# Low passes one split group late, GpSimd's groups at the layer heads, and one split tile made whole

**Profile.** How to read it: one execution, slowest core, us unless ns; L and a number is a source line. 1 busy time by engine, 2 the same in 40 slices (tenths; PEclk the granted TensorE clock), 3 DMA queues, 4 the chain that set the end, 5 groups by cost and what they waited for, 6 DMA issues and landing times.

```text
span 2450.1 us, 32788 instructions
## 1 busy us (share of the span) xinstructions
PE 2354.8 (96%) x8000; PEld 1498.7 (61%) x8000; DVE 2285.2 (93%) x2306; ACT 1345.9 (55%) x1598; POOL 2001.8 (82%) x1284
## 2 busy tenths in 40 slices
PE   1699999999999999999999999999999999999999
PEld 0366666666666666666666666666666666666655
DVE  2699999999999999999999999999999999999983
ACT  2355555555555555555555555555555555555552
POOL 3688888888888888888888888888888888888640
PEclk9899999999999999999999999999999999999999
DMA  8877778778778777877777788787777877877710
GB/s 176 166 210 220 178 207 220 203 186 219 220 175 220 210 198 191 219 220 174 218 214 197 192 216 220 174 219 216 195 194 216 218 175 210 226 188 201 205 56 1
DMA packets 403699, 475.43 MB, mean 194 GB/s; under 512 B 171393, under 2 KB 180609, under 8 KB 403409
## 3 DMA queue, kind: packets, MB, share of 16 engines
q1 hardware_dynamic: 304338, 310.69, 51.8%
q10 hardware_dynamic: 78864, 159.39, 20.6%
q0 software_dynamic: 20480, 5.15, 1.8%
HBM read 465.41 MB, written 9.71 MB: 194 GB/s over the span
## 4 chain that ended last, share of the span: by engine, by line
POOL 64%; issue 22%; PE 9%; DMA 2%; POOLq 1%; SPq 1%; ACT 1%; DVE 0%; DVEq 0%; ACTq 0%
POOL low L510 45%; POOL rows L480 19%; PE z L681 6%; DMA xb<-x_rows 1%; POOL index L469 1%; SPq L386 0%; DMA x_rows<-rows 0%; DMA rows<-table,index 0%; POOLq L322 0%; PE x L759 0%; ACT high L832 0%; DVE prod_pool L565 0%; PE z L778 0%; PE prod_dve L759 0%; PE z L780 0%
## 5 line engine op out<-in xcount | busy, mean ns | idle before, releaser
L510 POOL TENSOR_TENSOR low<-prod_pool,high 128x1024 fp32r<-128x1024 f32 (+1 forms) x576 | 1376.1, 2389 | 252.8 <-ACT high L832 243.6
L681 PE MATMUL z<-prod_whole,w_whole 128*128 128x512 f32 (+2 forms) x2304 | 1077.7, 594 | 53.5 <-DVE prod_whole L565 53.5
L681 PE MATMUL z<-high,w_high 128*128 128x512 f32 (+1 forms) x1856 | 940.0, 506 | 15.5 <-ACT high L832 15.4
L832 ACT ACTIVATE high<-prod_pool 128x1024 fp32r<-128x1024 f32 (+1 forms) x576 | 609.7, 1059 | 401.5 <-DVE prod_pool L565 380.9
L681 PE MATMUL z<-high,w_low 128*128 128x512 f32 (+1 forms) x1856 | 733.9, 395 | 0.0
L480 POOL DMA_INDIRECT rows<-table,index x640 | 611.4, 955 | 114.5 <-issue 89.2
L832 ACT ACTIVATE high<-prod_dve 128x1024 fp32r<-128x1024 f32 (+2 forms) x448 | 377.7, 843 | 561.9 <-DVE prod_dve L565 547.8
L681 PEld LDWEIGHTS z<-prod_whole,w_whole 128*128 128x128 f32 (+2 forms) x2304 | 437.1, 190 | 407.1 <-issue 361.5
L565 DVE TENSOR_TENSOR prod_whole<-xh,x 128x1024 f32<-128x1024 f32 (+1 forms) x512 | 583.3, 1150 | 50.7 <-ACT x L810 35.5
L565 DVE TENSOR_TENSOR prod_pool<-xh,x 128x1024 f32<-128x1024 f32 x512 | 621.7, 1214 | 3.9 <-POOL low L510 3.9
L681 PE MATMUL z<-low,w_high 128*128 128x512 f32 (+1 forms) x1728 | 557.0, 401 | 22.7 <-POOL low L510 22.7
(11 more groups left out here) (59 smaller groups left out, 405.1 us busy)
## 6 DMA issues: line engine op xcount, KB each, us to landing
xh<-x_rows SPq DMA_DIRECT2D x63, 2560.0 KB
xh<-x_rows ACTq DMA_DIRECT2D x63, 2432.0 KB
xb<-x_rows SPq DMA_DIRECT2D x128, 546.0 KB
xb<-x_rows SPq DMA_DIRECT2D x64, 468.0 KB
xa<-x_rows SPq DMA_DIRECT2D x192, 78.0 KB
rows<-table,index POOLq DMA_INDIRECT x640
xh<-x_rows SPq DMA_DIRECT2D x64, 128.0 KB
x_rows<-rows SPq DMA_DIRECT2D x256, 20.0 KB
```

The lines of the kernel that those rows point to most:

```text
L510: pool.tensor_tensor(low[0:g.rows, g.split_slot, 0:n, :], prod_pool[0:g.rows, g.slot, 0:n, :], high[0:g.rows, g.split_slot, 0:n, :].bitcas ...
L681: return pe.matmul(z[stage][:, :], weights[0:g.rows, table[stage, g.tiles[i]], :], src[0:g.rows, i, :], start=g.begins_layer and first, st ...
L832: act.activation(high[0:g.rows, g.split_slot, 0:n, :], src[0:g.rows, 0:n, :], ACT.Copy).then_inc(high_ready, 1)
```

**Old kernel.**

- median of 3 runs: 2449.73 us (2449.11 to 2450.12)
- profiled execution: 2451.98 us, span 2450.1 us
- PE (TensorE matmul) busy: 2354.8 us, 96%
- DVE (VectorE) busy: 2285.2 us, 93%
- POOL (GpSimd) busy: 2001.8 us, 82%
- ACT (ScalarE) busy: 1345.9 us, 55%
- granted TensorE clock, mean: 0.994

**Task.**

```python
e = jnp.stack([tbl_0[ids[:, 0]], ...], axis=1)          # (2048, 39, 16)
x0 = xk = inputs                                         # e
for idx, (W, b) in enumerate(params):                    # w0: 39x39x128, w1, w2: 39x64x128
    z = jnp.einsum('bhd,bkd,hks->bsd', x0, xk, W) + b[None, :, None]
    z = jax.nn.relu(z)
    if idx != n_layers - 1:
        half = z.shape[1] // 2
        xk = z[:, :half, :]
        direct.append(z[:, half:, :])
    else:
        direct.append(z)
logit = jnp.sum(jnp.concatenate(direct, axis=1), axis=-1)
...
h = jnp.concatenate([z, dense_ctx], axis=1)
h = jnp.maximum(h @ W_top1 + b_top1, 0.0)
h = jnp.maximum(h @ W_top2 + b_top2, 0.0)
y = h @ W_top3
```

**Patch.** The list of groups is new. GpSimd's groups stand at the head of layers 1 and 2. A split single tile of layer 1 (VectorE's) is gone: layer 1 has seven whole tiles where it had six, and twelve fully split ones where it had thirteen, and ends in a whole single. The number of groups, of products and of GpSimd's low parts per chunk is as before. TensorE no longer takes a split group's low passes right behind its high passes: they come behind the high passes of the next split group, or ahead of a half tile or of the layer's last group. Since groups are then finished in another order than they are made, each carries a count `used`, and all that wait for a buffer to be free wait for that.

```diff
 GROUPS = {
-    0: [(WHOLE, 6, 1), (BY_DVE, 0, 2), (BY_POOL, 2, 2), (WHOLE, 4, 2)],
-    1: [(WHOLE, 0, 2), (BY_DVE, 2, 1), (BY_POOL, 3, 2), (WHOLE, 5, 2), (BY_DVE, 7, 2), (BY_POOL, 9, 2),
-        (BY_DVE, HALF_TILE, 1), (BY_POOL, 11, 2), (WHOLE, 13, 2), (BY_DVE, 15, 2), (BY_POOL, 17, 2)],
-    2: [(WHOLE, 0, 2), (BY_POOL, 2, 2), (WHOLE, 4, 1), (BY_DVE, 5, 2), (BY_POOL, 7, 2), (WHOLE, 9, 2),
-        (BY_POOL, 11, 2), (WHOLE, 13, 2), (BY_DVE, HALF_TILE, 1), (BY_POOL, 15, 2), (WHOLE, 17, 2)],
+    0: [(WHOLE, 6, 1), (BY_POOL, 0, 2), (BY_DVE, 2, 2), (WHOLE, 4, 2)],
+    1: [(BY_POOL, 0, 2), (WHOLE, 2, 2), (BY_DVE, 4, 2), (BY_POOL, 6, 2), (WHOLE, 8, 2),
+        (BY_DVE, HALF_TILE, 1), (BY_POOL, 10, 2), (BY_POOL, 12, 2), (WHOLE, 14, 2), (BY_DVE, 16, 2),
+        (WHOLE, 18, 1)],
+    2: [(BY_POOL, 0, 2), (WHOLE, 2, 2), (WHOLE, 4, 2), (BY_POOL, 6, 2), (WHOLE, 8, 2), (BY_DVE, 10, 2),
+        (BY_POOL, 12, 2), (WHOLE, 14, 1), (BY_DVE, HALF_TILE, 1), (BY_POOL, 15, 2), (WHOLE, 17, 2)],
 }
...
+def in_order_of_use(groups):
+    behind = None
+    for g in groups:
+        late = g.split and not g.half
+        if behind and (late or g.half or g.ends_layer):
+            yield behind
+            behind = None
+        if late and not g.ends_layer:
+            behind = g
+        else:
+            yield g
+    assert not behind
...
+        begun = counts["all"]
+        stages[stage, c] = [Group(stage, c, g, counts, users) for g in range(len(GROUPS[stage]))]
+        for i, g in enumerate(in_order_of_use(stages[stage, c])):
+            g.used = begun + i + 1
...
                     if g.kind == WHOLE:
                         into = prod_whole[:, g.slot, :, :]
                         if g.before:
-                            wait_count(dve, products_used, c, g, g.before.n + 1, "all")
+                            wait_count(dve, products_used, c, g, g.before.used, "all")
...
+                behind = None
                 for g in groups(stage, c):
+                    late = g.split and not g.half
+                    if late:
+                        high_passes(g)
+                    if behind and (late or g.half or g.ends_layer):
+                        low_passes(behind)
+                        behind = None
                     if g.kind == WHOLE:
+                        whole_passes(g)
                     elif g.half:
+                        half_passes(g)
+                    elif g.ends_layer:
+                        low_passes(g)
                     else:
-                        wait_count(pe, high_ready, c, g, g.k + 1, "split")
-                        highs = high[:, g.split_slot, :, :]
-                        lows = low[:, g.split_slot, :, :]
-                        for i in every:
-                            mm(w_high, SPLIT_TILE, highs, i, i == 0)
-                            mm(w_low, SPLIT_TILE, highs, i)
-
-                        wait_count(pe, made, c, g, g.of_kind + 1, g.kind)
-                        for i in every:
-                            done = mm(w_high, SPLIT_TILE, lows, i, last=i == every[-1])
-                    done.then_inc(products_used, 1)
+                        behind = g
...
                 if g.split_before:
-                    wait_count(act, products_used, c, g, g.split_before.n + 1, "all")
+                    wait_count(act, products_used, c, g, g.split_before.used, "all")
```

More of the change, by code:

```diff
@@ L105, in __init__ @@
         self.split = self.kind != WHOLE
+        self.used = None
         self.n = counts["all"]
@@ L129, in plan @@
         order += [(1, c)] + [(0, c + 1)] * (c + 1 < CHUNKS) + [(2, c)]
-    return {(stage, c): [Group(stage, c, g, counts, users) for g in range(len(GROUPS[stage]))]
-            for stage, c in order}
+    stages = {}
+    for stage, c in order:
+        begun = counts["all"]
+        stages[stage, c] = [Group(stage, c, g, counts, users) for g in range(len(GROUPS[stage]))]
+        for i, g in enumerate(in_order_of_use(stages[stage, c])):
+            g.used = begun + i + 1
+    return stages
 PLAN = plan()
@@ L255, in tower @@
         LAST_SPLITS = [g for g in PLAN[2, CHUNKS - 1] if g.split]
-        WT2_FREE = 1 + max(g.n for g in LAST_SPLITS if SPLIT_TILE[2, g.tiles[0]] < wt2_end)
-        INPUTS_FREE = 1 + max(g.n for g in LAST_SPLITS
-                              if g.split_slot == 0 or SPLIT_TILE[2, g.tiles[0]] < ctx_end)
+        WT2_FREE = max(g.used for g in LAST_SPLITS if SPLIT_TILE[2, g.tiles[0]] < wt2_end)
+        INPUTS_FREE = max(g.used for g in LAST_SPLITS
+                          if g.split_slot == 0 or SPLIT_TILE[2, g.tiles[0]] < ctx_end)
         z = [bank(f"z{i}") for i in range(3)]
@@ L678, in contract, with mm @@
                     pe.wait_ge(relu_done[stage], (1 if stage == 2 else 3) * c.n)
-                for g in groups(stage, c):
[L680 to L687, removed]
+                def mm(g, weights, table, src, i, first=False, last=False):
+                    return pe.matmul(
+                        z[stage][:, :], weights[0:g.rows, table[stage, g.tiles[i]], :],
+                        src[0:g.rows, i, :], start=g.begins_layer and first,
+                        stop=g.ends_layer and last)
@@ new lines, in whole_passes, with half_passes @@
+                def whole_passes(g):
+                    wait_count(pe, products_ready, c, g, g.n + 1, "all")
+                    last = len(g.tiles) - 1
+                    for i in range(last + 1):
+                        done = mm(g, w_whole, WHOLE_TILE, prod_whole[:, g.slot, :, :], i, i == 0, i == last)
+                    done.then_inc(products_used, 1)
+                def half_passes(g):
+                    wait_count(pe, low_by_dve, c, g, g.of_kind + 1, BY_DVE)
+                    both = high[:, g.split_slot, :, :]
+                    mm(g, w_high, SPLIT_TILE, both, 0, True)
+                    mm(g, w_low, SPLIT_TILE, both, 0, last=True).then_inc(products_used, 1)
@@ new lines, in high_passes, with low_passes @@
+                def high_passes(g):
+                    wait_count(pe, high_ready, c, g, g.k + 1, "split")
+                    for i in range(len(g.tiles)):
+                        mm(g, w_high, SPLIT_TILE, high[:, g.split_slot, :, :], i, i == 0)
+                        mm(g, w_low, SPLIT_TILE, high[:, g.split_slot, :, :], i)
+                def low_passes(g):
+                    made = low_by_pool if g.kind == BY_POOL else low_by_dve
+                    wait_count(pe, made, c, g, g.of_kind + 1, g.kind)
+                    last = len(g.tiles) - 1
+                    for i in range(last + 1):
+                        done = mm(g, w_high, SPLIT_TILE, low[:, g.split_slot, :, :], i, last=i == last)
+                    done.then_inc(products_used, 1)
@@ L688, in contract @@
+                behind = None
+                for g in groups(stage, c):
+                    late = g.split and not g.half
[4 more added lines that the diff above has]
+                        behind = None
                     if g.kind == WHOLE:
-                        wait_count(pe, products_ready, c, g, g.n + 1, "all")
-                        src = prod_whole[:, g.slot, :, :]
@@ L692, in contract @@
-                        for i in every:
-                            done = mm(w_whole, WHOLE_TILE, src, i, i == 0, i == every[-1])
+                        whole_passes(g)
                     elif g.half:
-                        wait_count(pe, made, c, g, g.of_kind + 1, g.kind)
-                        both = high[:, g.split_slot, :, :]
-                        mm(w_high, SPLIT_TILE, both, 0, True)
-                        done = mm(w_low, SPLIT_TILE, both, 0, last=True)
-                    else:
-                        wait_count(pe, high_ready, c, g, g.k + 1, "split")
-                        highs = high[:, g.split_slot, :, :]
-                        lows = low[:, g.split_slot, :, :]
-                        for i in every:
-                            mm(w_high, SPLIT_TILE, highs, i, i == 0)
-                            mm(w_low, SPLIT_TILE, highs, i)
-                        wait_count(pe, made, c, g, g.of_kind + 1, g.kind)
-                        for i in every:
-                            done = mm(w_high, SPLIT_TILE, lows, i, last=i == every[-1])
@@ L793, in layer_out @@
                 end = groups(stage, c)[-1]
-                wait_count(act, products_used, c, end, end.n + 1, "all")
+                wait_count(act, products_used, c, end, end.used, "all")
                 begun = c.known and c.n == 0
```

**Effect.** Run time went down by 1.0%.

The changed kernel takes 2425.52 us (median of 4 runs, 2424.74 to 2426.42) against 2449.93 us before in the same comparison: ratio 0.990, 95% interval 0.9887 to 0.9912, so 24.4 us faster. The profiled executions took 2424.74 us (span 2422.9 us) and 2451.98 us (span 2450.1 us).

A forecast was written before the change was run, and what follows sets the result against it. TensorE was taken to bound the middle, VectorE just behind: a 35.47 us floor plus 0.13 us waiting gives 35.60 us per chunk, 0.15 us less; times 64 that is 9.5 us, so 2441 us, range 2433 to 2453.

The forecast's parts named there:

- the most that could come: Upper limit of the gain over the whole run: 0.28 us per chunk x 64 = 18 us.
- two terms of the sum: For the chunk after: TensorE's own work as a floor of 35.47 us, plus 0.13 us of waiting that stays.
- TensorE paces the middle, VectorE is just behind: Middle of the run: TensorE sets the pace; VectorE is idle only 3.9 us in eight chunks, so cannot run ahead.
- The sum of TensorE's own work: Per chunk before: 36 x 0.430 + 85 x 0.2333 = 35.3 us, leaving about 0.45 us of waiting.
- A chunk takes 35.75 us: Middle of the run before the change: (1490.7 - 1025.9) / 13 = 35.75 us per chunk.
- 0.13 us of the waiting stays: TensorE per chunk after: most waiting goes, 0.13 us remains above the 35.47 us floor, giving 35.60 us.
- The added unsplit tile costs 0.16 us per chunk: TensorE: one split tile traded for an unsplit one adds 0.16 us per chunk, 10 us over 64 chunks.
- The spared subtraction raises VectorE's slack from about 0.5 to above 1 us: VectorE, per chunk: one 0.685 us subtraction fewer, about 0.6 us of issue, so it should fill the buffers ahead of TensorE.
- Late low passes give 0.9 us or more: Low passes behind the next split group's high passes: each low part gains 0.9 us or more, exceeding the 0.73 us gap.
- GpSimd's low parts no longer end layer 1: End of layer 1: GpSimd's slow low parts no longer stand where everything behind the layer waits; no separate size given.
- The counter-case, GpSimd's two neighbours and 2460 us: Layer 1: adjacent GpSimd groups hold VectorE at two product buffers; waits stay, 10 us added, 2460 us; slower 0.14.

**Why the prediction was wrong in size.**

The prediction forecast 2441 us, 9 us faster; measured was 2425.5 us, 24.4 us faster, which is more than the 18 us that it called the most that could come.

**Main cause, as measured.** Before, TensorE stood still once per chunk, 39 times between 600 and 2000 us, 0.67 us each, waiting for GpSimd's low part of tiles 11 and 12 of layer 1. It was the second of two GpSimd groups close together, and its low passes came right behind its high passes. After, TensorE has no such gap and runs at its own pace: a steady chunk takes 35.35 us against 35.77 us, and the chain that ended last is 95% TensorE's where it was 64% GpSimd's. The difference of 0.41 us is what the waits had cost, 0.58 us, less 0.16 us of added matmul work.

**The steps that failed** are two terms of the sum. It allowed a chunk to become 0.15 us shorter, and it became 0.41 us shorter. Of the 0.26 us between, 0.12 us is TensorE's own work, put too high, 0.13 us is waiting that was said to stay and didn't, and the rest is rounding.

**It takes both halves of the change.** With the late passes alone and the old list the kernel took 2442.6 us (6 us faster than before): this gap went, and one of 0.54 us came up in layer 2. With the new list alone and the old order of passes it took 2533.0 us (84 us slower), since the new list puts two GpSimd groups side by side and TensorE waited 1.6 us at the second. With the new list and late passes for that group alone it took 2442.9 us, with one gap of 0.42 us per chunk left at the head of layer 2. With all late passes it is 2425.5 us.

Point by point:

- **"TensorE paces the middle, VectorE is just behind."** Half right. TensorE's own work was 35.19 of 35.77 us, but the chain that ended last ran 64% through GpSimd and 9% through TensorE; GpSimd paced the kernel before at one group per chunk. VectorE was just behind: with the old list, late passes and GpSimd first in layer 2, the kernel took 2443.7 us, and 54% of its chain was VectorE's at 35.63 us per steady chunk. The change's whole single takes a VectorE subtraction of 0.685 us, about 0.6 us of issue, off each chunk: 35.6 - 0.6 = 35.0 us, below TensorE's 35.35 us. That sum is an estimate; the run that was to show it alone (the whole change with the single split again, 2501.0 us) also ran short of high and low buffers.
- **The sum of TensorE's own work, a step that failed.** It was put at 35.31 us per chunk before and 35.47 us after; the chunk after, in which TensorE never waits, takes 35.35 us, which puts the one before at 35.35 - 0.16 = 35.19 us. The distance between rounded passes was taken as 0.2333 us, where it is 0.2323 us over 3,243 of them; 85 in a chunk make 0.085 us. The same for unsplit passes, 0.430 against 0.4290 us, makes 0.04 us. So the waiting was sized at 0.45 us where it was 0.58 us, and the largest possible gain at 0.28 us per chunk, where 0.41 us came.
- **"A chunk takes 35.75 us."** Right: taken over 13 chunks, and 35.77 us over 50.
- **"0.13 us of the waiting stays", the other step that failed.** No row stood behind this term. Nothing stayed: in 1400 us of the trace after, no weight load starts more than 0.01 us later than its kind's mean distance.
- **"The added unsplit tile costs 0.16 us per chunk."** Right: 2 x 0.4290 - 3 x 0.2323 = 0.16 us.
- **"The spared subtraction raises VectorE's slack from about 0.5 to above 1 us."** The work fell as said (VectorE's busy time by 40.7 us, 0.64 us per chunk), but the chunk became 0.41 us shorter with it, so about 0.2 us of slack per chunk was added, not 0.5 us or more.
- **"Late low passes give 0.9 us or more."** Right in kind. At the critical group they also let a whole pair pass: in the trace after, the low part that is ready at 1300.22 us is asked for at 1300.94 us instead of 1298.30 us.
- **"GpSimd's low parts no longer end layer 1."** True of the list, but the gap was not there; it stood three groups earlier. Layer 1 alone in an order that ends in a whole pair made the kernel slower, 2549.8 us.
- **The counter-case, GpSimd's two neighbours and 2460 us.** The hazard was real and larger than put: 2533.0 us without late passes. Without late passes it acted on TensorE's wait, 1.6 us at the second neighbour, and not on the two product buffers; the late passes took it away. The wait that the text described does occur in one run: with the whole change but layer 2's first two groups swapped back, VectorE waits 1.4 us per chunk for a product buffer at just these neighbours. The changed kernel escapes it (0.3 us).
- **What the text did not see:** GpSimd's place at the head of layer 2. With that one swap undone the changed kernel took 2480.0 us, with TensorE waiting 0.7 to 0.8 us per chunk for GpSimd late in layer 2 and 0.5 us in layer 1. That this comes of GpSimd beginning the layer's low parts a product later and working them back to back is argued from the order, not shown apart.

The Trainium skill, in "Perfetto Trace Analysis", section "Optimization Strategy", says that the same gap repeated along a stretch on the engine that should be saturated can mean that there isn't buffer space enough for the next tile. Here the gap repeats in each chunk, but its releaser is GpSimd's low part, and it went without a buffer being added. In some of the runs that moved groups buffers did run short: with late passes and the whole single at its old place (2540.1 us) VectorE waited 2.0 us per chunk for a whole buffer. The same skill, in "GPSIMD Engine Reference", section "Elementwise — side-by-side cycle accounting", gives a float32 add of two tensors with 2048 elements as 1.96 times as long on GpSimd as on VectorE; the trace of the kernel before agrees, 2389 ns against 1223 ns (1.95 times) for the same subtraction on 128 x 1024.

Not settled: how much of the gain over the late passes alone (17 us) is VectorE's slack and how much is GpSimd's place, since every run that took one of them away from the changed kernel also brought a wait for some buffer. A run with one more buffer could part them; none was made.

**What to carry to other kernels.**

When a fast engine consumes what a slow one makes, look for the one group per period where the slow engine's works stand close together, and move the consumer's use of it behind other ready work, rather than counting the mean load of either. In a pipeline with few buffers an order of groups is worth only what it is worth together with the order of use: here the new order of groups alone cost 84 us, the new order of use alone gained 6 us, and both gained 24 us. Take an engine's own pace from many rows: errors of 0.001 us in distances that occur 121 times per chunk were over a quarter of the whole gain. And take a period from the steady part: the short last chunk alone shifts the mean of all 63 by 0.1 us.

**What the runs showed that was not expected.**

- Swapping two neighbouring groups at the head of one layer, with no work changed, moved the time by 54.5 us (2425.5 to 2480.0 us) in the new list and by nothing that can be told apart (2442.6 and 2443.7 us, in two comparisons) in the old one.
- With the new list and the old order of passes, TensorE's wait of 1.6 us inside layer 1 was followed in the same chunk by waits of 2.0 us on ScalarE for a layer's output, 1.4 us on VectorE and 3.4 us on GpSimd.
- A tile contracted in float32 costs TensorE 2 x 0.429 = 0.86 us and a split tile 3 x 0.2323 = 0.70 us, at a granted clock of 1.00 (the 2.4 GHz level) between 200 and 2200 us in both kernels.
